# Attention opening on one core: queries issued by ACT, keys by SP, other orders on VectorE, GpSimd and TensorE

## The chip, the cores and the metric

One core of one Trainium2 chip. The metric is the device time of one execution in microseconds (us), the median of the runs. The engines of the core are TensorE (PE, with its weight loads shown as PEld), VectorE (DVE), ScalarE (ACT), GpSimd (POOL) and SyncE (SP, which here only issues DMAs). Each works through its own list in order; semaphores tie the lists together.

## The reference

```python
bias = braak_embed[braak_stages][..., None]     # one row of 512 per batch, along the sequence
q = x + bias                                    # x: 32 x 512 x 512, float32
attn = softmax(einsum('bsd,btd->bst', q, f))    # f serves as key and as value
out = x + einsum('bst,btd->bsd', attn, f)
```

The bias adds `embed[stage][s]` to every feature of query row s.

## The kernel before

There are 32 batches, each cut into C = 4 query tiles of 128 rows; a tile c has the batch c // 4. For each tile the kernel makes 128 x 512 scores, their softmax and 128 x 512 results. To keep float32 accuracy, every operand of a product is split in two parts that TensorE takes as float32r: `hi`, a rounded copy that ACT makes, and `lo`, the operand minus `hi`. A product is then three series of four matmuls: hi hi, lo hi and hi lo (the names in TensorE's code; "lo hi" has the low part of the stationary operand, so q_lo or pT_lo). A score tile and a value tile are twelve matmuls each.

The stages of a tile: the bias row is added to the transposed query tile in place (`add_bias`, GpSimd); ACT makes q_hi, VectorE q_lo; TensorE makes the scores (`scores`); VectorE the negated row maximum (`maximum`), ACT the exponentials and their sum (`exponentials`); SP moves the exponentials in four small DMAs so that blocks of 32 change partitions (`move_probabilities`), VectorE transposes within blocks into PSUM (`transpose_probabilities`); ACT makes pT_hi, VectorE pT_lo; TensorE makes the values (`values`, three tiles behind the scores); VectorE multiplies by the reciprocal of the sum and adds x (`result`); SP stores. For each batch the keys are split by ACT (`high_keys`) and VectorE (`low_keys`), the values by ACT (`high_values`) and GpSimd (`low_values`).

The order of the work on each engine is written out by hand for the opening (the first six tiles on ACT, VectorE and GpSimd, the first five on SP and TensorE); then `run_steps` unrolls or loops over one `step` per tile. Nothing after the opening is changed but for the counts of two semaphores.

In the opening before: SP issues the four key tiles and four query tiles of batch 0 (256 KB each, `in_fside_first` and `in_x_first`) in one hand-written order. ACT issues the stage numbers and, after VectorE has cleared a tile for it, the embedding; VectorE makes a one-hot column; TensorE multiplies it with the embedding to get the bias rows of tile 0 (`ps_bias0`) and of tiles 1 to 3 (`ps_bias`), and ACT copies the latter to SBUF. VectorE adds the bias to query tiles 0 and 1 (`add_first_bias`), GpSimd to 2 and 3. k_lo of key tiles 0 and 2 is made by GpSimd (`low_first_keys`), of 1 and 3 by VectorE. TensorE issues score tiles 0 to 4, value tiles 0 and 1, then score 5, value 2 and so on. A few zero matmuls (`idle`) run on TensorE ahead of the first product.

Of the kernel before, what the change touches and what calls it, by code (L numbers as in the profile page):

```python
# [25 lines left out]
POOL_K = (0, 2)  # L26
# [3 lines left out]
OPENING_PE = 5  # L30


def attention(nc, x_p, x_t, x_first, f_p, f_t, f_first, stage, embed, embed_rows, out):
# [3 lines left out]
    STAGES = embed.shape[0] // 2  # L37
# [51 lines left out]
    ps_bias0 = ps_o[0]  # L89
    ps_bias = ps_pT[0]  # L90
# [10 lines left out]
    bias0_in_psum = sem("bias0_in_psum")  # L101
# [63 lines left out]
    with nc.Block() as block:  # L165

        @block.sync
        def _(sp):
# [43 lines left out]
            def step(m, c):  # L212
# [72 lines left out]
            sp.wait_ge(klo_done, 2 * C - len(POOL_K))  # L285
# [6 lines left out]
        def _(pool):  # L292
# [40 lines left out]
            for n in POOL_K:  # L333
                low_first_keys(n)
# [376 lines left out]
```

## Time and profile before

| | |
|---|---|
| median of 3 runs | 711.96 us (711.96 to 713.12) |
| profiled execution | 712.71 us |
| its span, first to last instruction | 710.9 us |
| TensorE busy | 704.1 us (99%) |
| VectorE, ACT, GpSimd busy | 524.1, 365.9, 338.6 us |
| mean granted TensorE clock | 0.999 |
| HBM | 142.37 MB read, 33.55 MB written |

A busy share is an average over the span. Matmuls overlap in the records, so start times tell more than durations there. Times in the rows count from the start of the span.

### The profile page before, as it was taken

The page shows a single profiled execution, that of the slowest core. Times are in us where ns is not written, and L with a number is a line of the kernel's source. Part 1 is how long each engine was busy: PE and PEld are TensorE (multiplying, and loading weights), DVE is VectorE, ACT ScalarE, POOL GpSimd, SP SyncE. Part 2 cuts the span into 40 slices and gives each one's busy share as a digit, 9 for nine tenths or more (in the row PEclk, how much of TensorE's full clock was granted, in tenths as well). Part 3 has the DMA queues.
Part 4 walks back from the last instruction along what each step waited for, and adds up shares of the span by engine and source line. Part 5 has one row for each costly group of instructions (what it writes and reads, how often), then busy time and mean ns, then how long its engine had stood idle before and what let it go on. Part 6 is the DMA issues. An engine that isn't in the chain of part 4 may idle for free.

```text
span 710.9 us, 11767 instructions
## 1 busy us (share of the span) xinstructions
PE 704.1 (99%) x3081; PEld 579.9 (82%) x3081; DVE 524.1 (74%) x903; ACT 365.9 (51%) x771; POOL 338.6 (48%) x262
## 2 busy tenths in 40 slices
PE   8999999999999999999999999999999999999998
PEld 5788888888888888888888888888888888888886
DVE  5797777677777777777777777777877777777775
ACT  5664555455445544554555455445545554555441
POOL 4675544444454455444455544554454545435520
PEclk9999999999999999999999999999999999999999
DMA  9999999999999999999999999999999999999834
GB/s 319 317 362 341 281 294 290 313 307 307 302 295 306 306 305 290 305 300 291 309 306 289 287 321 314 290 298 297 308 315 290 289 306 309 302 293 307 271 99 170
DMA packets 116127, 209.70 MB, mean 295 GB/s; under 512 B 12932, under 2 KB 78468, under 8 KB 100112
## 3 DMA queue, kind: packets, MB, share of 16 engines
q1 hardware_dynamic: 116064, 209.50, 96.1%
q8 instruction: 6, 0.10, 0.1%
q14 instruction: 9, 0.07, 0.0%
q10 hardware_dynamic: 48, 0.03, 0.0%
HBM read 142.37 MB, written 33.55 MB: 247 GB/s over the span
## 4 chain that ended last, share of the span: by engine, by line
PE 96%; DVE 2%; DMA 1%; ACT 0%; SPq 0%; issue 0%; DVEq 0%
PE ps_o L603 49%; PE ps_s L603 47%; DMA k_sb<-in_fside_first 1%; DVE k_lo L470 1%; DVE q_lo L470 0%; DVE negmax L492 0%; SPq L239 0%; ACT k_hi L372 0%; ACT p_sb L397 0%; SPq L242 0%; DVE o_sb L520 0%; DVE ps_pT L508 0%; ACT pT_hi L390 0%; ACT q_hi L360 0%; DVE rowinv L500 0%
## 5 line engine op out<-in xcount | busy, mean ns | idle before, releaser
L321 POOL TENSOR_TENSOR v_lo<-v_sb,v_hi 128x512 fp32r<-128x512 f32 x128 | 171.4, 1340 | 246.5 <-ACT v_hi L382 246.4
L397 ACT ACTIVATE p_sb<-ps_s,negmax 128x512 f32<-128x512 f32 x128 | 88.0, 687 | 322.7 <-DVE negmax L492 322.6
L314 POOL TENSOR_TENSOR q_sb<-q_sb,bias 128x512 f32<-128x512 f32 x126 | 168.6, 1339 | 97.5 <-DMA q_sb<-in_x_t 95.7
L492 DVE TENSOR_REDUCE negmax<-ps_s 128x1 f32<-128x512 f32 x128 | 88.4, 691 | 152.3 <-PE ps_s L603 152.3
L603 PE MATMUL ps_s<-k_hi,q_lo 128*128 128x512 f32 x512 | 138.1, 391 | 0.3 <-DVE q_lo L470 0.3
L603 PE MATMUL ps_s<-k_hi,q_hi 128*128 128x512 f32 x512 | 138.3, 391 | 0.0
L603 PE MATMUL ps_o<-v_hi,pT_hi 128*128 128x512 f32 x512 | 137.4, 390 | 0.8 <-ACT pT_hi L390 0.7
L603 PE MATMUL ps_s<-k_lo,q_hi 128*128 128x512 f32 x512 | 138.0, 391 | 0.0
L603 PE MATMUL ps_o<-v_lo,pT_hi 128*128 128x512 f32 x512 | 137.2, 390 | 0.0
L603 PE MATMUL ps_o<-v_hi,pT_lo 128*128 128x512 f32 x512 | 137.0, 390 | 0.0
L603 PEld LDWEIGHTS ps_o<-v_hi,pT_hi 128*128 128x128 f32 x512 | 96.1, 188 | 21.4 <-ACT pT_hi L390 1.1
L603 PEld LDWEIGHTS ps_s<-k_hi,q_hi 128*128 128x128 f32 x512 | 96.5, 189 | 20.8 <-ACT q_hi L360 0.9
L603 PEld LDWEIGHTS ps_s<-k_hi,q_lo 128*128 128x128 f32 x512 | 96.5, 189 | 20.8 <-DVE q_lo L470 0.9
L603 PEld LDWEIGHTS ps_s<-k_lo,q_hi 128*128 128x128 f32 x512 | 96.4, 188 | 20.5 <-DVE k_lo L470 0.6
L603 PEld LDWEIGHTS ps_o<-v_lo,pT_hi 128*128 128x128 f32 x512 | 96.2, 188 | 20.2 <-POOL v_lo L321 0.4
L603 PEld LDWEIGHTS ps_o<-v_hi,pT_lo 128*128 128x128 f32 x512 | 96.2, 188 | 19.9
L470 DVE TENSOR_TENSOR q_lo<-q_sb,q_hi 128x512 fp32r<-128x512 f32 x128 | 100.1, 782 | 3.7 <-ACT q_hi L360 3.7
L470 DVE TENSOR_TENSOR pT_lo<-ps_pT,pT_hi 128x512 fp32r<-128x512 f32 x128 | 88.4, 691 | 19.4 <-ACT pT_hi L390 10.5
L470 DVE TENSOR_TENSOR k_lo<-k_sb,k_hi 128x512 fp32r<-128x512 f32 x126 | 94.3, 750 | 1.4 <-ACT k_hi L372 1.4
L520 DVE SCALAR_TENSOR_TENSOR o_sb<-ps_o,rowinv,x_sb 128x512 f32<-128x512 f32 x128 | 93.6, 731 | 2.0 <-PE ps_o L603 2.0
L508 DVE STREAM_TRANSPOSE ps_pT<-pb_sb 128x512 f32<-128x512 f32 x128 | 91.7, 717 | 1.2 <-DMA pb_sb<-p_sb 1.2
L360 ACT ACTIVATE q_hi<-q_sb 128x512 fp32r<-128x512 f32 x128 | 80.3, 628 | 4.7 <-POOL q_sb L314 2.8
(30 smaller groups left out, 295.4 us busy)
## 6 DMA issues: line engine op xcount, KB each, us to landing
v_sb<-in_fside SPq DMA_DIRECT2D x32, 1024.0 KB, 8.9
pb_sb<-p_sb SPq DMA_DIRECT2D x512, 64.0 KB, 5.1
x_sb<-in_x SPq DMA_DIRECT2D x32, 1024.0 KB, 8.2
out<-o_sb SPq DMA_DIRECT2D x128, 256.0 KB, 8.7
k_sb<-in_fside_t SPq DMA_DIRECT2D x31, 1024.0 KB, 8.8
q_sb<-in_x_t SPq DMA_DIRECT2D x30, 1024.0 KB, 8.9
bias<-in_embed_rows SPq DMA_DIRECT2D x31, 256.0 KB, 7.6
k_sb<-in_fside_first SPq DMA_DIRECT2D x4, 256.0 KB, 5.6
```

The source lines that it names most:

```text
L314: pool.tensor_tensor(tile, tile, rows, ALU.add).then_inc(q_ready, 1)
L321: pool.tensor_tensor(v_lo[:, half, n, :], v_sb[:, half, n, :], v_hi[:, half, n, :].bitcast(F32), ALU.subtract).then_inc(vlo_done, 1)
L360: act.activation(q_hi[:, c % 4, :, :], q_sb[:, c // C % 2, c % C, :, :], ACT.Copy).then_inc(qhi_done, 1)
L397: act.activation(p_sb[:, c % 4, :], ps_s[c % 4][:, :], ACT.Exp, bias=negmax[:, c % 4:c % 4 + 1], accum_out=rowsum[:, c % 4:c % 4 + 1]).the ...
L470: dve.tensor_tensor(dst, src, hi.bitcast(F32), ALU.subtract).then_inc(done, 1)
L492: dve.reduce_max(negmax[:, c % 4:c % 4 + 1], ps_s[c % 4][:, :], axis=AX.X, negate=True).then_inc(max_done, 1)
L508: dve.transpose(ps_pT[c % 2][:, :, :].rearrange("p c (j r) -> p r c j", r=C), pb_sb[:, c % 4, :, :].rearrange("p r (c u) -> p r c u", u=Q) ...
L520: dve.scalar_tensor_tensor(o_sb[:, c % 4, :], ps_o[c % 2][:, :], rowinv[:, c % 8:c % 8 + 1], x_sb[:, c // C % 2, c % C, :], ALU.mult, ALU. ...
L603: last = pe.matmul(bank, lhs, rhs, start=(i == 0), stop=(i == len(order) - 1))
```

## The change

Stage numbers and embedding come packed as one input of 12 rows (`small`), which SP loads first; SP then issues the four key tiles, waits for the stage row number and loads the bias rows of tiles 1 to 3 from the pre-broadcast `embed_rows` (192 KB), then the values of batch 0, the keys of batch 1, its first query tile and its bias. The four query tiles of batch 0 are issued by ACT, after its probe activation (with the table load). The 768 KB of queries 5 to 7 are issued after the moves of tile 2 instead of before those of tile 0, the values of batch 1 after the moves of tile 3 instead of ahead of them, x still after the moves of tile 1.

TensorE multiplies only for the bias row of tile 0, and runs four idle matmuls after it instead of one. VectorE makes the hi part of key tile 0 and all four k_lo of batch 0. GpSimd does nothing until VectorE has made q_lo 1; then it adds the bias to tiles 2 and 3, and its v_lo are placed before or between the adds of tiles 4 and 5. TensorE takes value tile 0 after score tile 3 and value tile 1 after score tile 4. The lists of ACT and VectorE are reordered to match.

```diff
+FIRST_K = 1
-OPENING_PE = 5
+OPENING_PE = 3
@@ SP
-            load_first_keys(0)
-            load_first_queries(0)
-            load_first_keys(1)
-            load_first_keys(2)
-            load_first_queries(1)
-            load_first_keys(3)
-            load_first_queries(2)
-            load_first_queries(3)
+            sp.dma_start(small_sb[:, :], small).then_inc(small_loaded, 16)
+            for n in range(C):
+                load_first_keys(n)
+
+            sp.wait_ge(stage_ready, 1)
+            row = sp.value_load(stage_row[0:1, 0:1], min_val=0, max_val=2 * STAGES - 1)
+            sp.dma_start(bias[:, 0, 1:, :], embed_rows[bass.ds(row, 1), :, P:]).then_inc(bias_loaded[0], 16)
+            load(sp, v_sb[:, 0, :, :], f_p, 0, 0, v_loaded[0])
             load(sp, k_sb[:, 1, :, :], f_t, 1, 0, k_loaded[1])
...
@@ GpSimd
-            for n in POOL_K:
-                low_first_keys(n)
+            pool.wait_ge(qlo_done, FIRST_Q)
             add_bias(0, 2)
             add_bias(0, 3)
+            low_values(0, 0)
+            low_values(0, 1)
+            low_values(0, 2)
             add_bias(0, 4)
-            for n in range(C):
-                low_values(0, n)
-            for n in range(C + 1, 2 * C):
-                add_bias(0, n)
+            low_values(0, 3)
+            add_bias(0, 5)
+            add_bias(0, 6)
+            add_bias(0, 7)
@@ ACT
+            for j in range(C):
+                act.dma_start(q_sb[:, 0, j, :, :], x_first[j, :, :, :]).then_inc(first_q_loaded[j], 16)
             high_queries(0, 0)
             high_keys(0, 1)
...
@@ VectorE
-            dve.wait_ge(bias0_in_psum, 1)
-            add_first_bias(0, ps_bias0[:, :P])
+            dve.wait_ge(bias_in_psum, 1)
+            add_first_bias(0, ps_bias[:, :P])
+            dve.wait_ge(first_k_loaded[0], 16)
+            dve.tensor_copy(k_hi[:, 0, 0, :], k_sb[:, 0, 0, :]).then_inc(first_khi_done, 1)
             low_queries(0, 0)
+            low_keys(0, 0)
             low_keys(0, 1)
             dve.wait_ge(bias_loaded[0], 16)
             add_first_bias(1, bias[:, 0, 1, :])
+            low_keys(0, 2)
             low_keys(0, 3)
             low_queries(0, 1)
             maximum(0, 0)
...
+            maximum(0, 2)
             low_keys(0, 4)
-            maximum(0, 2)
+            transpose_probabilities(0, 0)
+            low_probabilities(0, 0)
             low_keys(0, 5)
             low_keys(0, 6)
             low_queries(0, 4)
             maximum(0, 3)
             low_keys(0, 7)
             inverse(0, 0)
-            transpose_probabilities(0, 0)
-            low_probabilities(0, 0)
-            maximum(0, 4)
             transpose_probabilities(0, 1)
             low_probabilities(0, 1)
             inverse(0, 1)
-            low_queries(0, 5)
             result(0, 0)
             transpose_probabilities(0, 2)
-            low_queries(0, 6)
-            result(0, 1)
             low_probabilities(0, 2)
             inverse(0, 2)
+            maximum(0, 4)
+            transpose_probabilities(0, 3)
+            low_queries(0, 5)
+            result(0, 1)
+            low_probabilities(0, 3)
+            low_queries(0, 6)
@@ TensorE
-            pe.matmul(ps_bias0[:, :P], columns, embed_sb[:, :P], start=True, stop=True).then_inc(bias0_in_psum, 1)
-            pe.matmul(ps_bias[:, 1:, :], columns, embed_sb[:, P:], start=True, stop=True).then_inc(bias_in_psum, 1)
-            idle(1)
-            for c in range(C + 1):
+            pe.matmul(ps_bias[:, :P], onehot[:, 0:1].broadcast_to([2 * STAGES, P]), small_sb[:, :P].bitcast(F32),
+                      start=True, stop=True).then_inc(bias_in_psum, 1)
+            idle(4)
+            for c in range(OPENING_PE):
                 scores(0, c)
-            values(0, 0)
-            values(0, 1)
             run_steps(pe, step, first=OPENING_PE)
```

ACT's list after `high_keys(0, 1)` in the changed kernel: k_hi 2, k_hi 3, q_hi 1, exponential 0, q_hi 2, v_hi 0, q_hi 3, exponential 1, v_hi 1, v_hi 2, k_hi 4, exponential 2, v_hi 3, pT_hi 0, k_hi 5, k_hi 6, q_hi 4, k_hi 7, exponential 3, pT_hi 1, pT_hi 2, q_hi 5, exponential 4, q_hi 6, q_hi 7, pT_hi 3, v_hi 4, v_hi 5, exponential 5, v_hi 6.

## Rows read from the trace of the kernel before

**Rows 1.** The chain that ended last: start us, us, what.

```profile
24.81 5.38 PE ps_o L603 x21
...
696.59 10.89 PE ps_o L603 x48
```

**Rows 2.** Timeline: start, us, engine, line, operation, count [idle before, releaser].

```profile
6.70 0.73 PE L603 MATMUL ps_s<-k_hi,q_hi 128*128 128x512 f32 x1
...
7.23 0.63 PE L603 MATMUL ps_s<-k_lo,q_hi 128*128 128x512 f32 x1
```

**Rows 3.** Timeline, TensorE from 23 to 31 us.

```profile
23.77 1.54 PE L603 MATMUL ps_o<-v_hi,pT_hi 128*128 128x512 f32 x4 [0.73 <-ACT pT_hi L390]
...
27.25 1.11 PE L603 MATMUL ps_o<-v_hi,pT_hi 128*128 128x512 f32 x4
...
30.93 1.07 PE L603 MATMUL ps_s<-k_hi,q_lo 128*128 128x512 f32 x4
```

**Rows 4.** Timeline, the first 6 us: embedding, table load, bias.

```profile
1.42 0.30 ACTq L411 DMA_DIRECT2D embed_sb<-in_L_cond_braak_embed  x1
...
1.75 1.28 ACT L414 ACT_TABLE_LOAD   x1 [1.75 <-DVE embed_sb L532]
2.25 0.17 DVE L540 TENSOR_SCALAR stage_f<-stage_i 12x32 f32<-12x32 int32 x1 [0.79 <-DMA stage_i<-in_itok_B]
...
4.40 0.79 PE L673 MATMUL ps_o<-embed_sb,onehot 128*128 128x128 f32 x2 [1.19 <-DMA embed_sb<-in_L_cond_braak_embed]
...
5.23 0.69 DVE L463 TENSOR_TENSOR q_sb<-q_sb,ps_o 128x512 f32<-128x512 f32 x1 [2.49 <-PE ps_o L673]
```

**Rows 5.** DMA issues at 0.7, 1.2, 3.1, 19.3, 23 us: KB, us to landing.

```profile
k_sb<-in_fside_first SPq DMA_DIRECT2D x1, 256.0 KB, 2.7
...
q_sb<-in_x_first SPq DMA_DIRECT2D x1, 256.0 KB, 3.3
...
k_sb<-in_fside_first SPq DMA_DIRECT2D x1, 256.0 KB, 6.0
...
x_sb<-in_x SPq DMA_DIRECT2D x1, 1024.0 KB, 6.0
...
pb_sb<-p_sb SPq DMA_DIRECT2D x4, 64.0 KB, 5.4
```

**Rows 6.** Timeline from 7 to 13 us: ACT, VectorE and GpSimd.

```profile
7.74 0.47 ACT L420 ACTIVATE bias<-ps_pT 128x384 f32<-128x384 f32 x1
...
8.81 1.56 POOL L330 TENSOR_TENSOR k_lo<-k_sb,k_hi 128x512 fp32r<-128x512 f32 x1 [3.36 <-ACT k_hi L372]
...
9.78 1.13 DVE L470 TENSOR_TENSOR k_lo<-k_sb,k_hi 128x512 fp32r<-128x512 f32 x1 [0.56 <-ACT k_hi L372]
...
10.32 3.44 POOL L314 TENSOR_TENSOR q_sb<-q_sb,bias 128x512 f32<-128x512 f32 x2
...
10.84 1.77 DVE L470 TENSOR_TENSOR q_lo<-q_sb,q_hi 128x512 fp32r<-128x512 f32 x1
```

**Rows 7.** Stretches: length, busy us and count per engine, PE clock, DMA share, GB/s.

```profile
3.00:6.00 3.00, 1.81 (x6) 1.26 (x5) 0.69 (x1) 0.91 (x4) 1.26 (x1) 1.00 0.99 313
```

**Rows 8.** Timeline, VectorE from 15 to 30 us.

```profile
15.18 0.68 DVE L492 TENSOR_REDUCE negmax<-ps_s 128x1 f32<-128x512 f32 x1
...
18.44 1.28 DVE L470 TENSOR_TENSOR k_lo<-k_sb,k_hi 128x512 fp32r<-128x512 f32 x2
...
20.95 1.43 DVE L470 TENSOR_TENSOR k_lo<-k_sb,k_hi 128x512 fp32r<-128x512 f32 x1
...
22.38 0.70 DVE L508 STREAM_TRANSPOSE ps_pT<-pb_sb 128x512 f32<-128x512 f32 x1
...
28.79 1.10 DVE L470 TENSOR_TENSOR q_lo<-q_sb,q_hi 128x512 fp32r<-128x512 f32 x1 [1.66 <-ACT q_hi L360]
29.81 0.74 DVE L520 SCALAR_TENSOR_TENSOR o_sb<-ps_o,rowinv,x_sb 128x512 f32<-128x512 f32 x1
```

**Rows 9.** The chain that ended last, around exponential 0.

```profile
13.24 0.78 ACT p_sb L397 x2
```

More of the change, by code:

```diff
@@ L24, with attention @@
 FIRST_Q = 2
-POOL_K = (0, 2)
+FIRST_K = 1
 OPENING = 6
 OPENING_SP = 5
-OPENING_PE = 5
-def attention(nc, x_p, x_t, x_first, f_p, f_t, f_first, stage, embed, embed_rows, out):
+OPENING_PE = 3
+def attention(nc, x_p, x_t, x_first, f_p, f_t, f_first, small, embed_rows, out):
     B, S, D = out.shape
@@ L36, in attention @@
     N = B * C
-    STAGES = embed.shape[0] // 2
+    STAGES = small.shape[0] // 2
     assert S == D == C * P and C == 4 and N % UNROLL == 0
@@ L284, in _ @@
             store(0, 0)
-            sp.wait_ge(klo_done, 2 * C - len(POOL_K))
+            sp.wait_ge(klo_done, 2 * C)
             load_batch(0, 4)
@@ L425, in _ @@
             high_queries(0, 2)
+            high_values(0, 0)
             high_queries(0, 3)
             exponentials(0, 1)
+            high_values(0, 1)
+            high_values(0, 2)
             high_keys(0, 4)
+            exponentials(0, 2)
+            high_values(0, 3)
+            high_probabilities(0, 0)
             high_keys(0, 5)
@@ L448, in _ @@
             exponentials(0, 5)
-            high_probabilities(0, 3)
             high_values(0, 6)
@@ L478, in low_keys @@
                     half, n = c // C % 2, c % C
-                    low(m, c, k_lo[:, half, n, :], k_sb[:, half, n, :], k_hi[:, half, n, :], klo_done, khi_done)
+                    if opening(m, c, 0):
+                        dve.wait_ge(first_khi_done, 1)
+                    low(m, c - FIRST_K, k_lo[:, half, n, :], k_sb[:, half, n, :], k_hi[:, half, n, :], klo_done,
+                        khi_done)
             def low_probabilities(m, c):
@@ L616, in before @@
                         wait(pe, qlo_done, m, 8, c + 1)
-                    if kind == "hi hi" and c % C == 0:
-                        wait(pe, khi_done, m, 8, c + n + 1)
-                    if kind == "hi lo" and opening(m, c, 0):
-                        pe.wait_ge(pool_klo_done if n in POOL_K else klo_done, n // 2 + 1)
-                    elif kind == "hi lo" and c % C == 0:
-                        wait(pe, klo_done, m, 8, c + n + 1 - len(POOL_K))
+                    if kind == "hi hi" and opening(m, c, 0) and n == 0:
+                        pe.wait_ge(first_khi_done, 1)
+                    elif kind == "hi hi" and c % C == 0:
+                        wait(pe, khi_done, m, 8, c + n + 1 - FIRST_K)
+                    if kind == "hi lo" and c % C == 0:
+                        wait(pe, klo_done, m, 8, c + n + 1)
                 order = HH + LH + HL
                 if opening(m, c, 0):
-                    order = HH[:1] + HL[:1] + LH[:1] + HH[1:2] + LH[1:2] + HL[1:2] + HH[2:3] + LH[2:3] + HH[3:] + LH[3:] + HL[2:]
+                    order = HH[:1] + LH[:1] + HH[1:2] + LH[1:2] + HL[:2] + HH[2:3] + LH[2:3] + HH[3:] + LH[3:] + HL[2:]
                 wait(pe, exp_done, m, 8, c - 3)
@@ L700 @@
     embed_rows = np.ascontiguousarray(np.broadcast_to(embed[:, None, :], (embed.shape[0], P, S)))
+    stage = np.ascontiguousarray(inputs["itok_B_0_5"])
+    small = np.ascontiguousarray(np.concatenate([embed.view(np.int32), np.broadcast_to(stage, (embed.shape[0], B))], axis=1))
     arrays = {"in_x": x_p, "in_x_t": x_t, "in_x_first": x_first,
               "in_fside": f_p, "in_fside_t": f_t, "in_fside_first": f_first,
-              "in_itok_B_0_5": np.ascontiguousarray(inputs["itok_B_0_5"]),
-              "in_L0_cond_braak_embed": embed, "in_embed_rows": embed_rows}
+              "in_itok_B_0_5_and_embed": small, "in_embed_rows": embed_rows}
     args = [nc.dram_tensor(n, a.shape, mybir.dt.from_np(a.dtype), kind="ExternalInput").ap()
```

71 lines of the change are left out of this document (20 added, 51 removed).

## Prediction

> **What bounds the kernel now.** I read the page's heading and the chain that ended last first. From 24.81 us on the chain is TensorE alone; its last piece is four value tiles, 10.89 us [rows 1], so one tile of twelve matmuls takes 2.72 us. The whole work is 128 score tiles and 128 value tiles: 256 x 2.72 = 696.3 us. The first real matmul starts at 6.70 [rows 2] and the last ends at 696.59 + 10.89 = 707.48. So 4.5 us (707.48 - 6.70 - 696.3) are lost between the first matmul and 24.81, 6.7 us pass ahead of it and 3.4 us behind the last. The change touches only what lies ahead of 38 us. The page's busy share of 99% for TensorE says nothing of the opening, so I went by the timeline of its first 38 us.
>
> The measure that I use: both kernels have issued the same 88 matmuls (score tiles 0 to 4, value tiles 0 and 1, the first four of score tile 5) when the second four of score tile 5 start. In the kernel before that is at 30.93 us [rows 3], and TensorE waits for nothing after it. If nothing waits behind it in the changed kernel either, the whole time moves by what this start moves. I call it X.
>
> **Part 1, the bias.** Stage numbers and embedding come in one transfer, issued first. Before, VectorE used the stage numbers at 2.25, and the embedding, issued at 1.42, came last: its matmul started at 4.40, and the add of query tile 0 at 5.23 had idled 2.49 us for it [rows 4]. The small transfer should be in use by 2.25 to 2.75 (the stage row, and half a us for its 2 KB rows); then come two VectorE steps of 0.2 us and the 0.83 us from matmul to add (4.40 to 5.23): bias in PSUM at 3.5 to 4.0. This wait goes, and what is late next is the query tile itself.
>
> **Part 2, ACT issues the queries.** ACT's table load takes 1.28 us [rows 4] and now starts near 1.0, since it no longer waits for VectorE's clearing of the embedding tile. No row shows a DMA issue that stands behind work on ACT. If the issue runs ahead of the load, tile 0 is issued at 1.1; if it waits, at 2.5. The nearest rows: the first key tile landed 2.7 us and query tile 0 3.3 us after issue [rows 5]. So tile 0 lands between 3.8 and 5.8; I take 5.5, because the one pair of the trace, issue at 1.42 for 0.30 us and load at 1.75 [rows 4], stood one behind the other. From add to first matmul is 6.70 - 5.23 = 1.47 us: the first matmul starts at 6.9 (5.2 to 7.3), and the gain of part 1 is spent here. VectorE's copy of key tile 0 falls into the time in which ACT makes q_hi and costs nothing; without that cover it costs at most one VectorE step, 0.7 us.
>
> **Part 3, the bias rows of tiles 1 to 3.** Before, they were copied on chip by 7.74 + 0.47 = 8.2 [rows 6]. Now they are 192 KB behind the four key tiles on SP's queue, while ACT's four query tiles are in flight. Key tile 3 was the sixth of the eight tiles before and landed at 3.08 + 6.0 = 9.1 [rows 5]. If both queues share the engines evenly, the bias rows are the last but one of 8.75 tiles. I take 9.3, with 8.3 and 10.2 as ends. The engines' busy share is 0.99 from 3 to 6 us already [rows 7], so a second queue brings no more bytes. The Trainium skill, page "DMA: Bandwidth & Descriptors", section "Issuing engines are not separate DMA queues", says that transfers of several issuers share the same 16 engines and that only issue time is saved; by that rule part 2 can change nothing but the order, and the full share agrees.
>
> **Part 4, VectorE alone prepares tiles 0 and 1.** This is the real gain. k_lo of tile 3 took 1.13 us and q_lo of tile 1 took 1.77, against 0.69 for the form alone, and each ended half a us after a GpSimd operation did: 8.81 + 1.56 = 10.37, then 10.91; 10.32 + 3.44/2 = 12.04, then 12.61 [rows 6]. The two exclude each other. The Trainium skill, page "SBUF — State Buffer", section "SBUF: two separate sides", calls the pair of ports an exclusive lock against VectorE operations with two SBUF inputs; with a shared bandwidth instead the sum below would be some 0.7 us less. In the changed kernel GpSimd waits until q_lo of tile 1 is done. VectorE goes: add of tile 1 at 9.3, k_lo 2, k_lo 3, q_lo 1, at 0.6 us from start to start (two k_lo took 1.28 [rows 8]): q_lo 1 is done at 9.3 + 1.8 + 0.69 = 11.8, against 12.61. Gain 0.8 us.
>
> **Part 5, tiles 2 and 3 wait.** GpSimd's add of tile 2 starts at 11.8, not at 10.32; queued behind this wait are both adds and all v_lo, and ACT's q_hi 2 and 3 wait for the adds. Add 2 takes 1.4 us, to 13.2 (1.3 to 1.7). Maximum 0 starts at 11.8, exponential 0 at 12.5 and, read out, takes 0.8 (0.78 [rows 9]), so q_hi 2 is made from 13.4 to 14.0. q_lo 2 then meets GpSimd in add 3 until 14.6, and ends at 15.1: maximum 1 starts at 15.1, against 15.18 [rows 8]. The 0.8 us is given back.
>
> **Part 6, value tile 0 one place earlier.** TensorE now needs transpose 0 after four score tiles instead of five. After exponential 1 (15.8 to 16.6) ACT has two v_hi and k_hi 4, 0.55 us each: 18.25; k_lo 4 starts at 18.3, transpose 0 at 18.9. The moves allow it: the first lot is issued from 13.4 on, over 2.5 us, and with the first key tile's 2.7 us [rows 5] is there at 18.6. Transpose to first value matmul was 23.77 - 22.38 = 1.39 us [rows 3, 8]: value tile 0 at 20.3. TensorE has work until 25.7, against 27.25 before for the same matmuls [rows 3].
>
> But VectorE's list up to transpose 1 is long: transpose, pT_lo 0 (1.39 + 0.6), k_lo 5, k_lo 6, q_lo 4, maximum 3, k_lo 7 (5 x 0.61) and a reciprocal, 0.08: 5.1 us. In it GpSimd runs v_lo, add and v_lo, and two of the k_lo meet it. k_lo 7 of before took 1.43 so, 0.74 more [rows 8]; twice that is 1.5 (bounds 0 and 2 x 1.08, from q_lo 1). Transpose 1 starts at 18.9 + 5.1 + 1.5 = 25.5, value tile 1 at 26.9, against 27.25.
>
> From transpose 1 VectorE has: transpose, pT_lo 1 (2.0), reciprocal 0.08, result 0 (0.74 less an overlap of 0.08 [rows 8]), transpose, pT_lo 2 (2.0), reciprocal 0.08, maximum 4 (0.61), transpose 3 (0.62): 6.05; then q_lo 5 itself, 0.69. So X = 25.5 + 6.05 + 0.69 = 32.2. Before, q_lo 5 stood ahead of result 0 and transpose 2, and was done at 28.79 + 1.10 = 29.89 [rows 8]. **Sum:** 32.2 - 30.9 = +1.3 us.
>
> **Part 7, the loads that are moved.** The 768 KB of queries 5 to 7 are issued behind the moves of tile 2, near 22.0, and land some 6 us later (the 1 MB x tile took 6.0 [rows 5]), at 28: add 5 ends at 29.4, q_hi 5 at 30.0, before q_lo 5 is due. Values of batch 1 and keys of batch 2 are issued near 28, 2 to 5 us later than before; ACT may wait for them some 3 us, while TensorE has four tiles in hand. I cost that at nothing, and at 1 us without that cover.
>
> The four added idle matmuls may bring the clock up earlier. Later matmuls follow each other by 10.89 / 48 = 0.227 us [rows 1], the level of 2.4 GHz for 512 columns; the one at 7.23 lasts 0.63 us [rows 2], that of 1.2 GHz, though the granted clock reads 1.00 [rows 7]. Eight matmuls gained to the higher level are worth 8 x 0.2 = 1.6 us, but score tile 1 waits for q_lo 1 at 11.8 anyway: I count nothing.
>
> **From the profile to the time.** The profiled execution took 712.71 us around its span of 710.9; the median is 711.96. The shift goes onto the median: 711.96 + 1.3 = **713.2 us**.
>
> **The rivals.** (a) The early part wins: bias at 8.3 moves all by -1.0, and no k_lo meets GpSimd, -1.5. X = 29.7, 710.7 us, and down to 710.0 if the clock rises early too. For it: GpSimd's list has gaps, and the two k_lo at 18.44 met nothing [rows 8]. (b) Slower: the moves of tile 3. They can't be issued before exponential 3, near 25.4, behind 768 KB and the rest of x. The last is issued at 27.9, and with the 5.4 us of a loaded queue [rows 5] lands at 33.3; transpose 3 stands ahead of q_lo 5, so X = 33.3 + 0.62 + 0.69 = 34.6, 715.6 us, or 714.7 with a landing 0.9 us quicker. It decides from a landing after 30.9, when VectorE gets there. (c) The bias rows land last, at 10.2: 0.9 on every later step, 714.1 us. (d) The first part doesn't do what it says, since query tile 0, late behind the table load, keeps the first matmul at 7.3: inside the forecast, as the later steps hang on part 3.
>
> **Chances.** Forecast 0.40 (own range 712.3 to 714.0), (a) 0.27, (b) 0.20, (c) with (d) 0.13. A measurement tells about 0.2%, 1.4 us, from no change: 710.5 to 713.4 is the same. Faster: most of (a), 0.16. Same: 0.26 of the forecast, 0.11 of (a), 0.07 of the others: 0.44. Slower: 0.14 of the forecast, 0.26 of (b) and (c): 0.40. The range leaves out one in ten at either side: 710.2 to 715.2.
>
> **What would show it.** Right: maximum 0 near 11.8; no k_lo or q_lo of tiles 0 and 1 above 0.8 us; value tile 0 near 20.3, transpose 1 near 25.5; a TensorE wait of 1 to 2 us for q_lo ahead of the second four of score tile 5, and none after. Wrong: bias rows before 8.5, value tile 1 before 26, transpose 3 idle for the moves, or a wait in tile 8 or later because v or k came late.

## The result and the profile after

The changed kernel takes 715.47 us (median, 715.20 to 715.71), the kernel before 712.11 us beside it (711.96 to 714.88): ratio 1.0041, 95% interval 1.0030 to 1.0052. It is 3.4 us slower, more than twice the 1.4 us that the prediction took as the least a measurement can tell from no change. The profiled execution took 715.56 us around a span of 713.7, 2.8 more than the 710.9 of before. The forecast was 713.2 us and its range ended at 715.2: it had the way right, slower, and missed the size by 2.3 us.

The first 6 us, timeline of all engines, answering to [rows 2, 4, 5]; columns are start, us, engine, line, operation, tile, count, [idle before, releaser].

```profile
0.72 1.28 ACT L398 ACT_TABLE_LOAD   x1 [0.72 <-PEq L671]
...
0.88 1.36 ACTq L401 DMA_DIRECT2D q_sb<-in_x_first  x3
...
2.48 0.17 DVE L524 TENSOR_SCALAR stage_f<-small_sb 12x32 f32<-12x32 int32 x1 [1.37 <-DMA small_sb<-in_itok_B_and_embed]
...
3.97 0.69 DVE L446 TENSOR_TENSOR q_sb<-q_sb,ps_o 128x512 f32<-128x512 f32 x1 [0.99 <-PE ps_o L659]
4.05 0.36 SPq L242 DMA_DIRECT2D bias<-in_embed_rows  x1
...
5.74 0.63 PE L591 MATMUL ps_s<-k_hi,q_hi 128*128 128x512 f32 x1
```

ACT issued three of its query tiles from 0.88 us on, while the table load of 0.72 to 2.00 ran; query tile 0 was there by 3.97, when the bias was, and the first matmul came at 5.74, 1.0 us earlier than before.

VectorE from 9 to 32 us, its timeline, answering to [rows 6, 8].

```profile
9.32 0.69 DVE L446 TENSOR_TENSOR q_sb<-q_sb,bias 128x512 f32<-128x512 f32 x1 [2.07 <-DMA bias<-in_embed_rows]
9.93 1.29 DVE L453 TENSOR_TENSOR k_lo<-k_sb,k_hi 128x512 fp32r<-128x512 f32 x2
...
11.81 0.69 DVE L478 TENSOR_REDUCE negmax<-ps_s 128x1 f32<-128x512 f32 x1
...
14.94 0.68 DVE L478 TENSOR_REDUCE negmax<-ps_s 128x1 f32<-128x512 f32 x1
...
18.79 0.71 DVE L494 STREAM_TRANSPOSE ps_pT<-pb_sb 128x512 f32<-128x512 f32 x1
...
20.78 2.75 DVE L453 TENSOR_TENSOR k_lo<-k_sb,k_hi 128x512 fp32r<-128x512 f32 x2
...
25.33 0.70 DVE L494 STREAM_TRANSPOSE ps_pT<-pb_sb 128x512 f32<-128x512 f32 x1
...
30.66 0.72 DVE L494 STREAM_TRANSPOSE ps_pT<-pb_sb 128x512 f32<-128x512 f32 x1
31.29 0.99 DVE L453 TENSOR_TENSOR q_lo<-q_sb,q_hi 128x512 fp32r<-128x512 f32 x1
```

Beside the two k_lo at 20.78 stand these rows of GpSimd's timeline; the pair takes 2.75 us, where two took 1.29 at 9.93 with GpSimd idle, and it ends at 23.53, half a us after GpSimd's v_lo (22.99).

```profile
19.98 1.30 POOL L304 TENSOR_TENSOR q_sb<-q_sb,bias 128x512 f32<-128x512 f32 x1
21.23 1.76 POOL L311 TENSOR_TENSOR v_lo<-v_sb,v_hi 128x512 fp32r<-128x512 f32 x1
```

TensorE from 20 to 33 us, its timeline, answering to [rows 3].

```profile
20.19 1.20 PE L591 MATMUL ps_o<-v_hi,pT_hi 128*128 128x512 f32 x4 [0.18 <-ACT pT_hi L379]
...
26.71 1.20 PE L591 MATMUL ps_o<-v_hi,pT_hi 128*128 128x512 f32 x4 [0.39 <-ACT pT_hi L379]
...
30.07 1.17 PE L591 MATMUL ps_s<-k_hi,q_hi 128*128 128x512 f32 x4 [0.34 <-ACT q_hi L348]
32.33 1.19 PE L591 MATMUL ps_s<-k_hi,q_lo 128*128 128x512 f32 x4 [1.09 <-DVE q_lo L453]
```

X, the start of the second four of score tile 5, is 32.33 against 30.93: **+1.40 us**, the loss that was forecast. A second loss comes later. This is the chain that ended last, from 36 to 56 us of the kernel after.

```profile
36.08 0.55 SPq L179
...
38.50 11.01 DMA pb_sb<-p_sb
...
49.53 0.73 DVE ps_pT L494
50.26 1.26 DVE k_lo L453
51.52 0.04 issue
51.56 0.50 PE ps_s L591
```

The four moves of tile 5 (exponentials on their way to transpose 5) are issued from 36.08 on; the one that matters takes 11.01 us. Transpose 5 waits for them, k_lo of the next keys is queued behind it on VectorE, and TensorE stands in score tile 8. By the timeline of TensorE:

```profile
49.90 0.84 PE L591 MATMUL ps_s<-k_lo,q_hi 128*128 128x512 f32 x3
51.56 0.50 PE L591 MATMUL ps_s<-k_lo,q_hi 128*128 128x512 f32 x1 [0.82 <-DVE k_lo L453]
```

51.56 - 49.90 - 3 x 0.227 = **0.98 us**. TensorE starts score tile 9 at 54.66, before at 51.78: 2.88 us later, 1.40 and 0.98 of it the two waits and the rest waits of 0.1 to 0.2 us. Nothing is lost after that.

What the DMA engines did meanwhile is seen in the stretches of 6 us: length, busy us and count per engine, TensorE clock, DMA share, GB/s. First after, then before.

```profile
12.00:18.00 6.00, 6.00 (x28) 4.92 (x27) 3.98 (x5) 4.83 (x10) 5.13 (x4) 1.00 0.65 232
18.00:24.00 6.00, 5.76 (x24) 4.14 (x23) 5.33 (x7) 4.09 (x8) 4.98 (x4) 1.00 0.75 218
24.00:30.00 6.00, 5.34 (x22) 3.63 (x21) 4.67 (x10) 2.54 (x5) 2.02 (x2) 1.00 0.87 230
30.00:36.00 6.00, 4.84 (x20) 3.73 (x21) 5.82 (x11) 4.25 (x10) 3.29 (x4) 1.00 0.91 381
36.00:42.00 6.00, 6.00 (x29) 4.95 (x28) 3.24 (x6) 2.07 (x4) 2.19 (x2) 1.00 1.04 322
```

```profile
12.00:18.00 6.00, 5.72 (x25) 4.29 (x24) 4.37 (x7) 3.92 (x9) 3.18 (x3) 1.00 1.01 384
...
24.00:30.00 6.00, 5.97 (x24) 4.23 (x24) 3.64 (x7) 3.28 (x7) 5.69 (x5) 1.00 1.09 344
```

The changed kernel uses the DMA engines at two thirds and at seven eighths where the kernel before filled them: (384 - 232) + (344 - 230) = 266 GB/s less over 6 us each, 1.6 MB. More in its first 12 us wins some back; by 30 us it has moved 8.0 MB (the five stretches summed), before 9.1. Values of batch 1, keys and queries of batch 2 are then issued in a row from 28 us on (the queries 5 to 7 at 22), the keys of batch 3 at 35.35, and the moves of tile 5 stand behind them from 36.08 on. This is a reading of the two traces; which of it makes the wait is tried below.

### The profile page after: what moved, and what is told of

Same layout as the page of the kernel before. It is cut to its first block, busy times and chain, and to the rows that moved or that the text cites. A ratio compares the mean times of both kernels' runs of the same rounds, so it can differ in the third digit from the quotient of the medians.

```text
span 713.7 us, 11730 instructions
## 1 busy us (share of the span) xinstructions
PE 705.6 (99%) x3082; PEld 579.3 (81%) x3082; DVE 522.9 (73%) x904; ACT 365.8 (51%) x769; POOL 331.1 (46%) x260
## 3 DMA queue, kind: packets, MB, share of 16 engines
q10 hardware_dynamic: 576, 1.05, 0.5%
## 4 chain that ended last, share of the span: by engine, by line
PE 93%; DVE 2%; DMA 2%; SPq 1%; issue 1%; ACT 1%; DVEq 0%; ACTq 0%
PE ps_o L591 47%; PE ps_s L591 46%; DMA pb_sb<-p_sb 2%; DVE k_lo L453 1%; DMA bias<-in_embed_rows 1%; DVE ps_pT L494 0%; DVE negmax L478 0%; ACT pT_hi L379 0%; SPq L179 0%; SPq L234 0%; DVE o_sb L506 0%; DVE q_lo L453 0%; ACT q_hi L348 0%; DVE pT_lo L453 0%; SPq L241 0%
## 5 line engine op out<-in xcount | busy, mean ns | idle before, releaser
L311 POOL TENSOR_TENSOR v_lo<-v_sb,v_hi 128x512 fp32r<-128x512 f32 x128 | 168.8, 1319 | 243.1 <-ACT v_hi L371 243.1
L453 DVE TENSOR_TENSOR q_lo<-q_sb,q_hi 128x512 fp32r<-128x512 f32 x128 | 96.4, 753 | 1.8 <-ACT q_hi L348 1.8
L453 DVE TENSOR_TENSOR k_lo<-k_sb,k_hi 128x512 fp32r<-128x512 f32 x128 | 96.6, 757 | 0.7 <-ACT k_hi L361 0.7
```

The costliest lines, as they stand in the source:

```text
L311: pool.tensor_tensor(v_lo[:, half, n, :], v_sb[:, half, n, :], v_hi[:, half, n, :].bitcast(F32), ALU.subtract).then_inc(vlo_done, 1)
L453: dve.tensor_tensor(dst, src, hi.bitcast(F32), ALU.subtract).then_inc(done, 1)
```

## The experiments

Two causes for +1.4 and +0.98, and rivals to both, were put to the chip. In the diffs, `-` is the changed kernel. Times are medians; the kernel before ran beside each set (712.82, 712.15 and 712.27 us). The interval of a ratio holds the spread of the kernel before too, so some intervals overlap that of the change (1.0030 to 1.0052); where they do, the single executions and the traces decide, against 715.20 to 715.71 for the change.

**Loads back in their old place.**

```diff
@@ SP
             load_bias(0, 1)
+            sp.dma_start(q_sb[:, 1, 1:, :, :].rearrange("p j n s -> p j (n s)"), x_t_rows[1, :, 1:, :]
+                         ).then_inc(q_loaded[1], 16)
             sp.wait_ge(exp_done, 1)
...
             move_probabilities(0, 2)
-            sp.dma_start(q_sb[:, 1, 1:, :, :].rearrange("p j n s -> p j (n s)"), x_t_rows[1, :, 1:, :]
-                         ).then_inc(q_loaded[1], 16)
+            load(sp, v_sb[:, 1, :, :], f_p, 1, 0, v_loaded[1])
             sp.wait_ge(exp_done, 4)
             move_probabilities(0, 3)
-            load(sp, v_sb[:, 1, :, :], f_p, 1, 0, v_loaded[1])
```

> The changed kernel with only the moved loads put back: the 768 KB of queries 5 to 7 ahead of the moves of tile 0, the values of batch 1 ahead of the moves of tile 3. Theory: the loss of 2.8 us in the span is two losses, 1.4 us ahead of the second four matmuls of score tile 5 (VectorE's order) and 1.4 us in score tile 8 (transpose 5 waits for the moves of tile 5, which stand behind loads issued late). Then this run has no TensorE wait in tile 8 and keeps the first loss (start of the second four of score tile 5 at 32.3): 1.4 us below the changed kernel, about 714.1 us, up to 0.5 more if the first moves come later behind the 768 KB. Rival: the second loss only follows from the first, whatever the loads do: the time stays within 0.3 us of the changed kernel, 715.2 to 715.8.

Measured 717.57 us, ratio 1.0071 (1.0057 to 1.0085): slower than the change, not faster. In the trace the wait in tile 8 is gone, as the theory had it, but X is 34.43: value tile 1 came at 29.14, against 26.71. None of the transposes 0 to 5 waits for its moves there. Key tiles 2 and 3 came later (k_hi 2 at 8.83, against 8.06) and transpose 0 with them (19.77, against 18.79); and with its queries early, GpSimd adds the bias to tiles 5 to 7 from 23.79 on, not from 27.98, and meets q_lo 4 and k_lo 7 (1.77 and 1.17 us, against 0.68 each):

```profile
24.30 1.77 DVE L453 TENSOR_TENSOR q_lo<-q_sb,q_hi 128x512 fp32r<-128x512 f32 x1
```

The profiled execution, 716.34 us, is the fastest of its five; the others took 717.4 to 717.9, and what more they lost has no trace.

**q_lo 5 earlier.**

```diff
@@ VectorE
             inverse(0, 1)
+            low_queries(0, 5)
             result(0, 0)
@@ ACT
+            high_queries(0, 5)
             high_probabilities(0, 2)
-            high_queries(0, 5)
```

> The changed kernel with only q_lo 5 moved up on VectorE (ahead of result 0 and transpose 2) and q_hi 5 ahead of pT_hi 2 on ACT, as before the change. Theory: q_hi 5 is ready near 30.0 because its tile lands at 28, q_lo 5 near 30.8; the second four of score tile 5 start near 30.9 instead of 32.3, and the wait in tile 8 stays: 714.1 us. Rival (one loss only follows from the other): both go, 712.6 us. Second rival (the late tile of queries 5 to 7 is the true cause, not VectorE's order): q_lo 5 waits for q_hi 5, holds transposes 2 and 3 back and nothing is gained, 715.2 or more.

Measured 717.33 us, 1.0063 (1.0049 to 1.0077). VectorE's timeline: q_lo 5 now waits for q_hi and its tile, and holds up transposes 2 and 3. TensorE is 0.7 us earlier at X (31.66) and stands for 2.1 us in score tile 6; the stretches that follow show a granted clock of 0.90 and 0.82.

```profile
30.52 1.08 DVE L453 TENSOR_TENSOR q_lo<-q_sb,q_hi 128x512 fp32r<-128x512 f32 x1 [2.82 <-ACT q_hi L348]
```

```profile
36.00:42.00 6.00, 3.89 (x15) 2.75 (x14) 4.30 (x7) 3.93 (x9) 4.15 (x3) 0.90 0.92 321
42.00:48.00 6.00, 6.00 (x23) 4.88 (x22) 5.79 (x7) 4.22 (x10) 6.00 (x5) 0.82 1.02 341
```

So two things hold q_lo 5: its place behind a full list, and queries that land only near 28. The second rival, that the late queries stop the gain, came nearest. At the earlier place VectorE stands idle for them, and the whole loses.

**Both.** The two edits above together.

> Both of the preceding edits at once. Theory: both losses go and they add up: 2.8 us below the changed kernel, 712.6 us, with the second four of score tile 5 at or before 31.0 and no later wait of TensorE. If value tile 0 one place earlier has any use, it shows here as a time below that of the kernel before (the two tiles before score tile 5 were ended 0.9 us earlier in the trace of the changed kernel than in the one before): down to 711.3 us. Rival: a part of the loss sits elsewhere, 713.5 us or more.

Measured 717.65 us, 1.0073 (1.0059 to 1.0087). Neither loss went. In this trace transpose 0 waited for its moves, issued behind the 768 KB, TensorE came to value tile 0 2.7 us late, and the granted clock fell. X is 34.27, and with both loads in their old place the wait in tile 8 is there again: transpose 5 idles 1.50 us for its moves, and the last four matmuls of the score tile are held for 0.9 us.

```profile
21.44 0.73 DVE L494 STREAM_TRANSPOSE ps_pT<-pb_sb 128x512 f32<-128x512 f32 x1 [2.29 <-DMA pb_sb<-p_sb]
```

```profile
24.00:27.00 3.00, 3.00 (x10) 2.34 (x9) 3.00 (x3) 0.88 (x2) 3.00 (x2) 0.56 1.06 365
```

**The first part alone:** the small transfer, ACT's queries, VectorE alone on tiles 0 and 1; from exponential 0 and maximum 0 on, the orders of before on all engines, and its places of the loads.

```diff
-OPENING_PE = 3
+OPENING_PE = 5
...
@@ GpSimd
-            low_values(0, 0)
-            low_values(0, 1)
-            low_values(0, 2)
             add_bias(0, 4)
-            low_values(0, 3)
-            add_bias(0, 5)
-            add_bias(0, 6)
-            add_bias(0, 7)
+            for n in range(C):
+                low_values(0, n)
+            for n in range(C + 1, 2 * C):
+                add_bias(0, n)
...
@@ TensorE
-            for c in range(OPENING_PE):
+            for c in range(C + 1):
                 scores(0, c)
+            values(0, 0)
+            values(0, 1)
```

> Only the first part of the change: the small transfer first, the queries issued by ACT, bias rows by a transfer, VectorE alone on tiles 0 and 1, GpSimd waiting for q_lo 1. From exponential 0 and maximum 0 on, all orders and loads are those before the change. Theory: the first part gains what the trace shows at maximum 1 (14.94 against 15.18): 0.2 us, 711.9 us. Rival 1: its gain of 0.7 us at maximum 0 holds: 711.4 us. Rival 2: the first part is the loser, because the bias rows come last: 713.0 us or more.

Measured 713.45 us, 1.0010 (1.0001 to 1.0019). The first part earns nothing; by the two ratios (1.0041 - 1.0010) 2.2 us of the loss sit in the later orders and loads. Rival 2 had the number but not the reason: X is 30.83, 0.10 earlier than before, so the bias rows lose nothing. The span is 0.7 us longer than before because this trace has a wait in tile 8 too, of 0.72 us:

```profile
47.70 0.73 DVE L491 STREAM_TRANSPOSE ps_pT<-pb_sb 128x512 f32<-128x512 f32 x1 [1.18 <-DMA pb_sb<-p_sb]
49.45 0.50 PE L588 MATMUL ps_s<-k_lo,q_hi 128*128 128x512 f32 x1 [0.56 <-DVE k_lo L450]
```

Here queries 5 to 7 and the values of batch 1 stand in their old place, and 9.0 MB had come by 30 us, as before the change. But the moves of tile 5 were issued 0.63 us after the keys of batch 3 (34.12 and 34.75; in the changed kernel 0.73, in the kernel before 3.0) and took 9.0 us. So a wait in tile 8 does not need the moved loads.

**Half of the keys of batch 3** (the upper half isn't loaded, so those scores are of other keys), to shorten what lies ahead of the moves of tile 5.

```diff
-            load_batch(0, 4)
+            sp.dma_start(k_sb[:, 1, :C // 2, :], f_t[3, :, :C // 2, :]).then_inc(k_loaded[1], 16)
```

> The changed kernel, whose load of batch 3's keys brings only the first two of the four key tiles (512 KB are left out, so the output of batch 3 is not the reference's). That load is issued at 35.35 us, right ahead of the moves of tile 5. Theory after the first four runs: the DMA engines are full from 30 us on, and what the changed kernel leaves idle between 12 and 30 us (8.0 MB moved by 30 us, 9.1 MB before) comes back as a late landing of the moves of tile 5, for which transpose 5 and then k_lo 11 and score tile 8 wait. 512 KB less ahead of the moves is 1.4 us at 360 GB/s: they land at 48.1 instead of 49.5, the wait of 0.8 to 1.0 us in tile 8 goes, 714.4 us against 715.5. The wait ahead of score tile 5's second four stays. Rival: the wait in tile 8 comes from VectorE or GpSimd (locks around 46 to 50 us): no change, 715.3 to 715.7.

Measured 714.76 us, 1.0033 (1.0020 to 1.0045), span 713.2. Four of its five executions lie below all of the change. The wait in tile 8 is gone; X is 33.15 in this execution, in which key tile 1 came late (k_hi 1 at 7.09, against 5.66). 713.7 - 0.98 + 0.82 = 713.5, against the 713.2 of its span: the gain is the wait, to 0.3 us.

**Values of batch 1 alone back** ahead of the moves of tile 3.

```diff
@@ SP
+            load(sp, v_sb[:, 1, :, :], f_p, 1, 0, v_loaded[1])
             sp.wait_ge(exp_done, 4)
             move_probabilities(0, 3)
-            load(sp, v_sb[:, 1, :, :], f_p, 1, 0, v_loaded[1])
```

> The changed kernel with only the values of batch 1 put back ahead of the moves of tile 3; queries 5 to 7 stay behind the moves of tile 2. Theory (DMA idle early, missing later): 1 MB more is moved before 30 us, the moves of tile 0 keep their early landing, so transpose 0 stays at 18.8; no wait in tile 8: 714.4 us. If the moves of tile 3 land behind the 1 MB and after 30.7, transpose 3 and q_lo 5 go later by as much: 714.4 to 715.5. Rival: as in the first run with the loads back, 717 us and a waiting transpose 0; that would say that the values, and not the 768 KB of queries, did the harm there.

Measured 716.40 us (714.73 to 718.62), 1.0055 (1.0040 to 1.0071), above both forms of the theory and below the rival; two of its six executions are faster than any of the change, so the median alone does not show a loss. In the trace X is 33.81, 1.5 us later than in the change, by the wait of the prediction's rival (b): transpose 3 idle for its moves, q_lo 5 behind it.

```profile
32.45 0.73 DVE L494 STREAM_TRANSPOSE ps_pT<-pb_sb 128x512 f32<-128x512 f32 x1 [1.75 <-DMA pb_sb<-p_sb]
33.09 0.67 DVE L453 TENSOR_TENSOR q_lo<-q_sb,q_hi 128x512 fp32r<-128x512 f32 x1
```

These moves took 5.2 us from issue to landing behind the values, and 2.2 in the change; transpose 0 is not late (18.75), and tile 8 has no wait. So this move of a load does in the change what it is for.

**No GpSimd work beside k_lo 5 and 6:** v_lo 2 and 3 of batch 0 are cleared instead of computed, and the add of tile 4 covers 8 of 128 columns.

```diff
@@ GpSimd
+                if opening(m, c, C) and c == C:
+                    tile, rows = tile[:, :, :8], rows[:, :, :8]
...
+                if opening(m, c, C - 1) and c >= 2:
+                    pool.memset(v_lo[:, half, n, :].bitcast(F32), 0.0).then_inc(vlo_done, 1)
+                    return
```

> The changed kernel, in which GpSimd's v_lo of value tiles 2 and 3 of batch 0 are a memset instead of a subtraction, and its bias add to query tile 4 covers 8 of 128 columns (so the output of batch 0 and of tile 4 is not the reference's). These three met k_lo 5 and k_lo 6 on VectorE (together 2.75 us instead of 1.29). Theory (exclusion of two SBUF readers): k_lo 5 and 6 take 0.69 each, transpose 1 starts 1.4 us earlier, near 23.9, value tile 1 no longer waits, and q_lo 5 is ready near 30.6, since its tile lands at 28 whatever VectorE does: second four of score tile 5 near 30.9 instead of 32.3, 714.2 us. Rival: k_lo 5 and 6 are long for another reason (DMA writes, ACT): they stay at 2.7 us and the time at 715.5.

Measured 714.29 us, 1.0027 (1.0017 to 1.0037), seven of eight executions below all of the change. VectorE's timeline, then TensorE's:

```profile
20.56 1.28 DVE L458 TENSOR_TENSOR k_lo<-k_sb,k_hi 128x512 fp32r<-128x512 f32 x2
```

```profile
30.03 1.16 PE L596 MATMUL ps_s<-k_hi,q_hi 128*128 128x512 f32 x4 [1.60 <-ACT q_hi L353]
31.06 1.21 PE L596 MATMUL ps_s<-k_hi,q_lo 128*128 128x512 f32 x4
```

The two k_lo take 1.28 us, 1.47 less, and X moves from 32.33 to 31.06. Of the +1.40, 1.27 is this pair. What ends the wait now is q_hi 5, whose queries were issued at 22: the next bound stands right behind the one removed. The wait in tile 8 stays, 0.99 us.

**Values earlier, on top of the first part alone** (the diff is against that kernel).

```diff
@@ ACT
             high_queries(0, 2)
+            high_values(0, 0)
             high_queries(0, 3)
...
             high_keys(0, 6)
+            high_values(0, 1)
             high_queries(0, 4)
             exponentials(0, 2)
             high_keys(0, 7)
-            high_values(0, 0)
-            high_values(0, 1)
-            exponentials(0, 3)
-            high_probabilities(0, 0)
             high_values(0, 2)
             high_values(0, 3)
+            exponentials(0, 3)
+            high_probabilities(0, 0)
             exponentials(0, 4)
@@ GpSimd
+            low_values(0, 0)
             add_bias(0, 4)
-            for n in range(C):
+            for n in range(1, C):
```

> The first part of the change alone, as in the fourth run, and v_hi 0 to 3 on ACT and v_lo 0 on GpSimd earlier, in gaps that both had; TensorE's, VectorE's and SP's orders are those before the change. In the fourth run value tile 0 lost 0.25, 0.47 and 0.60 us to v_hi and v_lo. Theory: these go, value tile 1 starts at 26.1 instead of 27.1, score tile 5 at 28.9, and q_lo 5 at 28.7 is in time: 1 us below the fourth run, 712.4 us, and about 0.4 below the kernel before, if the DMA queue lets it. Rival (DMA queue as the bound from 30 us on): what is won ahead of tile 5 is lost again in tile 8, waiting for transpose 5: 713.4 us, no gain.

Measured 713.98 us, 1.0024 (1.0015 to 1.0033), against 1.0010 with the first part alone. The two intervals overlap, so there is no gain, and a loss is not shown. In the profiled execution (714.85, 0.9 above the median) q_lo 4 meets v_lo, at the very place where TensorE waits (1.48 us, until 23.58):

```profile
21.77 1.75 DVE L451 TENSOR_TENSOR q_lo<-q_sb,q_hi 128x512 fp32r<-128x512 f32 x1
```

**Keys of batch 3 behind the moves of tile 5,** everything computed.

```diff
@@ SP
             sp.wait_ge(klo_done, 2 * C)
-            load_batch(0, 4)
...
                 move_probabilities(m, c)
+                if isinstance(m, int) and m == 0 and c == 5:
+                    load_batch(0, 4)
```

> The changed kernel, with the keys of batch 3 (1 MB) issued behind the moves of tile 5 instead of just ahead of them; everything is computed. Theory A: the 0.98 us that TensorE waits in score tile 8 come from the moves of tile 5 standing in the DMA queues behind this megabyte. One megabyte at the 322 to 381 GB/s of 30 to 42 us is 2.7 to 3.3 us less ahead of them: landing some 8 us after issue instead of 11.0, transpose 5 no longer late, no wait in tile 8, the time 715.5 - 1.0 = 714.5 us (714.0 to 714.9). The second four of score tile 5 stay at 32.3. Theory B: the megabyte is only moved on to whatever is read next (bias rows of batch 3, x, the moves of tile 6), so the wait appears at transpose 6 or in tile 9 with about the same length: 715.5 us (715.0 to 716.2).

Measured 714.42 us, 1.0031 (1.0020 to 1.0041); theory A had 714.5. Seven of its eight executions (713.96 to 714.60) lie below all five of the change. The moves of tile 5 took 7.9 us instead of 11. The trace shows transpose 5 without idle time and no late matmul in tile 8; nor does TensorE wait later, though transpose 6 idles 1.07 us.

```profile
48.41 0.71 DVE L495 STREAM_TRANSPOSE ps_pT<-pb_sb 128x512 f32<-128x512 f32 x1
```

The second loss goes with the place of this megabyte.

**The same, and the add of tile 4 ahead of v_lo 1.**

```diff
@@ GpSimd
             low_values(0, 0)
+            add_bias(0, 4)
             low_values(0, 1)
             low_values(0, 2)
-            add_bias(0, 4)
             low_values(0, 3)
```

> As the run before, and GpSimd makes the add of tile 4 right behind v_lo 0, ahead of v_lo 1, 2 and 3, so that its gap from 16.17 to 17.03 us is used; everything is computed. Theory A (the +1.4 us ahead of score tile 5 are GpSimd's operations over k_lo 5 and k_lo 6): GpSimd's list then ends near 21.5 instead of 22.99; k_lo 6 starts up to 1.2 us earlier, but k_lo 4 at 18.02 now meets v_lo 1 and transpose 0 may slip by 0.4 to 0.8. Second four of score tile 5 at 31.5 (31.1 to 32.0), 713.7 us (713.2 to 714.3). Theory B (each VectorE operation with both operands in SBUF pays for some GpSimd operation wherever that is put): score tile 5 unchanged at 32.3 or later, and the time that of the run before.

Measured 714.58 us, 1.0037 (1.0025 to 1.0049), no gain over the run before, and X at 32.37: theory B. The timeline has k_lo 4 at 1.65 us, 0.8 more than in the run before, ahead of transpose 0, and the pair k_lo 5 and 6 at 1.62, 1.1 less.

```profile
18.17 1.65 DVE L454 TENSOR_TENSOR k_lo<-k_sb,k_hi 128x512 fp32r<-128x512 f32 x1
...
21.73 1.62 DVE L454 TENSOR_TENSOR k_lo<-k_sb,k_hi 128x512 fp32r<-128x512 f32 x2
```

**Both causes taken away** (the keys behind the moves, and GpSimd's work left out as above).

> Both suspected causes taken away at once: keys of batch 3 behind the moves of tile 5, and GpSimd does not make v_lo 2 and 3 (it clears them) and adds the bias to 8 of 128 columns of query tile 4 only, so that part of the values' low half and of one bias is left out. Theory A (two separate terms that add): 714.29 us of the kernel with the second change alone, less the 0.98 us wait in tile 8: 713.3 us (712.8 to 713.8), span near 711.4; second four of score tile 5 at 31.1, no wait in tile 8. Theory B (the lost time has a common cause further ahead, the DMA debt, and one wait takes the place of the other): 714.0 to 714.6 us with a wait of 0.5 us or more left in tiles 5 to 9.

Measured 713.18 us, 1.0010 (1.0001 to 1.0020). The parts alone gave 715.47 - 714.29 = 1.18 and 715.47 - 714.42 = 1.05; their sum predicts 713.24. Within the noise they are separate and they add. (The profiled execution of this kernel, 714.77, is the slowest of its eleven: key tile 2 was late, k_hi 2 at 8.88, and the granted clock read 0.52 from 12 to 15 us. So X is 32.70 in it, not 31.1; tile 8 has no wait.)

**Queries issued by SP,** in the order of before.

```diff
@@ ACT
-            for j in range(C):
-                act.dma_start(q_sb[:, 0, j, :, :], x_first[j, :, :, :]).then_inc(first_q_loaded[j], 16)
@@ SP (k0 q0 k1 k2 q1 k3 q2 q3, then the bias rows)
+            sp.dma_start(q_sb[:, 0, 0, :, :], x_first[0, :, :, :]).then_inc(first_q_loaded[0], 16)
```

> The changed kernel with the four query tiles of batch 0 issued by SP in the order of the kernel before (k0 q0 k1 k2 q1 k3 q2 q3), still behind the small transfer and ahead of the bias rows; ACT issues nothing. Theory A (who issues changes only the first matmul, since the add of tile 1 waits for the bias rows behind the same 2 MB): query tile 0 lands near 4.9 instead of by 3.9, first matmul near 6.6 instead of 5.7, bias rows at 9.3 to 9.6, maximum 0 at 11.8 to 12.1, second four of score tile 5 at 32.3 to 32.6, the time 715.5 to 715.9 us. Theory B (the early start is worth its full 0.9 us): 716.4 us. Theory C (the two queues at once delay the keys, and SP alone brings them earlier): add of tile 1 unchanged but k_hi 2 and 3 without waits, 715.2 us.

Measured 717.02 us (716.60 to 717.97), 1.0067 (1.0053 to 1.0080), +1.55 us over the change, beyond all three theories. SP's issue of the bias rows slips behind the eight tiles, the two k_lo behind the add of tile 1 start 1.03 us later, and TensorE is still at its lower level when score tile 1 runs. Timeline rows of SP, VectorE and TensorE:

```profile
5.95 0.35 SPq L248 DMA_DIRECT2D bias<-in_embed_rows  x1
```

```profile
10.96 1.29 DVE L457 TENSOR_TENSOR k_lo<-k_sb,k_hi 128x512 fp32r<-128x512 f32 x2
...
17.14 0.69 DVE L482 TENSOR_REDUCE negmax<-ps_s 128x1 f32<-128x512 f32 x1 [1.13 <-PE ps_s L595]
```

```profile
12.90 1.91 PE L595 MATMUL ps_s<-k_hi,q_hi 128*128 128x512 f32 x4
14.60 1.59 PE L595 MATMUL ps_s<-k_hi,q_lo 128*128 128x512 f32 x4
16.03 1.07 PE L595 MATMUL ps_s<-k_lo,q_hi 128*128 128x512 f32 x4
```

Four matmuls from 12.90 to 14.60 are 0.43 us each (1.2 GHz, though the granted clock reads 1.00), from 16.03 on 0.227 (2.4 GHz). Maximum 1 waits for TensorE and starts at 17.14 against 14.94, and X is 34.30, 1.97 later (the profiled execution is 0.7 us above the median). So ACT's issue of the queries is the part of the change that does pay, against this order on SP. Issuer and order were changed together, and how much of the 1.55 us each has, and how much is TensorE's level, was not tried apart.

No kernel beats the one before: the nearest are the first part alone and the one with both causes gone, which leaves work out (1.0010 each).

## Why the prediction was right or wrong

**Part 1** held: stage numbers in use at 2.48 (2.25 to 2.75 forecast), bias added at 3.97.

**Part 2** missed twice. The choice between an issue ahead of the table load and behind it fell on the wrong side: the issue ran beside the load, and the first matmul came at 5.74, not 6.9 (inside the 5.2 to 7.3). And "by that rule part 2 can change nothing but the order" was the wrong reading. The Trainium skill, page "DMA: Bandwidth & Descriptors", section "Issuing engines are not separate DMA queues", grants a second issuer the time that it takes to issue. The last run shows what that is here: the bias rows are issued at 5.95 instead of 4.05, and the total, in which order and clock play a part too, is 1.55 us longer. The forecast gave the bias rows 9.3 us without counting any issue time; that they came at 9.3 is in this respect luck.

**Parts 3 and 4** held: rows in use at 9.32 (forecast 9.3), maximum 0 at 11.81 (11.8), no k_lo or q_lo of tiles 0 and 1 above 0.8 us a piece. One reading beside them did not: a busy share of 0.99 was taken to mean that no more bytes can come, but the same stretch from 3 to 6 us moved 379 GB/s after the change, against 313 before. Why is not shown.

**Part 5** held: GpSimd from 11.90, maximum 1 at 14.94 (15.1). The gain of the first part was given back, and the kernel with that part alone says so (X at 30.83, against 30.93 before). The four added idle matmuls were rightly counted as nothing: matmuls follow each other at the higher level from about 9 us on, before from about 10, but TensorE then waits for k_lo (0.44 us, until 10.67).

**Part 6** held to 0.2 us at every station: transpose 0 at 18.79 (18.9), value tile 0 at 20.19 (20.3), transpose 1 at 25.33 (25.5), X at 32.33 (32.2). The term of 1.5 us for the meeting of k_lo 5 and 6 with GpSimd was 2.75 - 1.28 = 1.47 in the trace, and taking it away moved X by 1.27. The rule of the page "SBUF — State Buffer", section "SBUF: two separate sides", in the Trainium skill is an exclusive lock between GpSimd and a VectorE operation with two SBUF inputs. The trace agrees, as k_lo 6 ends half a us after v_lo, and so do both numbers. That it is a lock and not a shared bandwidth rests on this timing alone. Rival (a) counted on no such meeting.

**Part 7 is the step that failed:** "I cost that at nothing, and at 1 us without that cover." With it failed the premise that nothing waits behind X. Part 7 looked at who waits for the late loads, and those covers held (the values kept ACT idle for 0.64 us). It did not look at who stands behind loads in the DMA queues: the four moves of tile 5, issued 0.73 us behind the keys of batch 3, took 11 us, where they took 7.9 before. The price was 0.98 us of TensorE's time in tile 8 in the trace, and 1.05 us in the median when this one megabyte was put behind the moves. "What would show it" did name a wait in tile 8, but for values or keys that come late.

How far the moved loads themselves made this queue stays open. The DMA engines had room in the stretches they left and none in the one they joined, which speaks for it. But with the loads in their old place the wait was gone in one trace and there in two: both edits together, and the first part alone.

**Rival (b)** had 715.6 us, close to the 715.47 measured, by a mechanism that did not occur: the moves of tile 3 landed 2.2 us after issue, because the change had cleared the queue ahead of them, and transpose 3 never waited. The run with the values back shows that wait, and that it is real.

**From the profile to the time.** The sum now: 1.40 + 0.98 and 0.4 of small waits is 2.8, the difference of the spans. The medians differ by 3.36, some 0.5 more, because the profiled execution of before (712.71) was above its median (712.11), while that of after lies on it. The forecast put +1.3, reckoned from the profiled execution, on the median, and nothing in its sum stood for these 0.5 us. What makes the executions of one kernel differ stays open: in the traces of kernels that load it in the same way k_hi 1 starts between 5.61 and 7.32 us, but no run fixes this.

## What to carry to other kernels

A load that is moved has two prices: who waits for it, and who is behind it in the queues at its new place. It is the next small, urgent transfer that pays: here 1 MB of keys right ahead of four moves of 64 KB cost 1.05 us, and the values of batch 1 ahead of the moves of tile 3 made these land 3 us later. Look at the DMA share of the stretch that a load joins, and at what is issued next there. And before a VectorE operation on two SBUF operands goes to a place beside GpSimd's work, price the meeting; moved elsewhere in a full list it only met another.

## What was not expected of the hardware

- DMA issues on ACT ran during its table load: issued from 0.88 us, load from 0.72 to 2.00. The activation ahead of them in the list (2.02) waited for the load, the issues did not.
- Three waits of TensorE were followed by a lower granted clock: 2.11 us (q_lo 5 earlier) by 0.90 and 0.82 over 6 us each, 2.21 us (values back) by 0.89 and 0.82, 2.55 us (both) by 0.56 over 3 us. A fourth fall, 0.52 from 12 to 15 us in the run with both causes gone, came after waits of 0.96 and 0.41 us. After the wait of 1.60 us in the run without GpSimd's work 1.00 was granted, and throughout in the changed kernel. In the first, the span without it would be 713.7 - 0.67 (X) + 2.28 (score tile 6, late) - 0.98 (tile 8) = 714.3 us, and it is 716.0: some 1.7 us more. Eight matmuls from 40.76 to 44.13 are 0.42 us each there instead of 0.227, which is 1.6 of them.
- At the start, a matmul takes 0.43 us to the next at a granted clock of 1.00, and the change to 0.227 came near 9 us in the changed kernel but only after 15 us where the queries were issued by SP and TensorE's first matmul came 0.4 us later, with more waits among the next ones; in the run with half of the keys of batch 3, where key tile 1 was late, it came after 12 us. Which of these waits decides was not tried.
- A move of 64 KB took 2.2 us in one stretch of the changed kernel and 11.0 us in another, behind the loads issued ahead of it, one of them 1 MB issued 0.73 us before the first move.
